# DTW alignment: whole-chunk decision matrices on GpSimd instead of VectorE pieces and ScalarE copies

### What is the reference?

```python
r = d_ij + jnp.minimum(jnp.minimum(up, left), diag)
...
cd = jnp.where((i > 0) & (j > 0), R[jnp.maximum(i - 1, 0), jnp.maximum(j - 1, 0)], BIG)
cu = jnp.where(i > 0, R[jnp.maximum(i - 1, 0), j], BIG)
cl = jnp.where(j > 0, R[i, jnp.maximum(j - 1, 0)], BIG)
choice = jnp.argmin(jnp.stack([cd, cu, cl]))
ni = jnp.where(choice <= 1, i - 1, i)
nj = jnp.where((choice == 0) | (choice == 2), j - 1, j)
```

### Which lines change?

VectorE keeps only the six pieces of `best` (the minimum of `cu` and `cd`) per chunk, after the scans of slots 1 to 6; the extra pieces between shuffle and scan go. GpSimd runs four instructions per chunk, each over 128 x 528 elements: `down = cd - cu`, `above = (down > 0) * 1024`, `left = best - cl`, `near = (left <= 0)`; the second and the fourth read their f32 input transposed and write f16 into the final matrices. ScalarE's copies and the f16 chunk buffers go. GpSimd waits for `freed` (signalled in the first slot of the next chunk) and for `coded` (after the sixth piece), and VectorE waits for `lefted` in slot 14 of each chunk.

```diff
--- before.py
+++ after.py
@@ -281,8 +281,7 @@
         step = [sb(f"dist_chunk{i}", [P, CH, RB], F32) for i in range(2)]
         m = sb("m", [P, 2 * CH, RB], F32)
         best = sb("best", [P, CH, RB], F32)
-        kept_n = [sb(f"chunk_near{i}", [P, CH, RB], F16) for i in range(2)]
-        kept_a = [sb(f"chunk_above{i}", [P, CH, RB], F16) for i in range(2)]
+        down, left = sb("less_down", [P, CH, RB], F32), sb("less_left", [P, CH, RB], F32)
         loaded = [sem(f"dist_loaded{i}") for i in range(2)]
         freed = [sem(f"dist_freed{i}") for i in range(2)]
         minned = [sem(f"minned{i}") for i in range(2)]
@@ -299,11 +298,10 @@
         ps_j = es.enter_context(nc.psum_tensor("ps_j", [P, 512], F32))
         squared, normed, jnormed = sem("d_squared"), sem("d_normed"), sem("d_jnormed")
         stored = [sem(f"d_stored{j}") for j in range(len(STORES))]
-        ruled, coded, kept = sem("ruled"), sem("coded"), sem("kept")
+        coded, lowered, raised = sem("coded"), sem("lowered"), sem("raised")
+        lefted, neared = sem("lefted"), sem("neared")
         shift_up = [NBLK - 1] + list(range(NBLK - 1))
         shares = ((0, 3), (3, 3), (6, 3), (9, 3), (12, 2), (14, 2))
-        pieces = [(op, s0, n) for op in range(3) for s0, n in shares]
-        LATE = (5, 9, 13)
         LAST = 2 * CH
         cuts = [(sum(WIDTHS[:q]), sum(WIDTHS[:q + 1])) for q in range(len(WIDTHS))]
 
@@ -348,6 +346,29 @@
                 nc.gpsimd.memset(m[:, :, :], FAR).then_inc(blank, 1)
                 nc.gpsimd.memset(w[:, :, :], FAR).then_inc(blank, 1)
 
+                def wide(t):
+                    return t[:, :, :].rearrange("p s r -> p r s")
+
+                for n in range(NCH + 1):
+                    h = 1 - n % 2
+                    a = h * CH
+                    pool.wait_ge(freed[h], (n + 1) // 2 + 1)
+                    if n:
+                        pool.wait_ge(raised, n)
+                    nc.gpsimd.tensor_tensor(down[:, :, :], w[:, a:a + CH, 0:RB], w[:, a + 1:a + CH + 1, 0:RB],
+                                            ALU.subtract).then_inc(lowered, 1)
+                    pool.wait_ge(lowered, n + 1)
+                    nc.gpsimd.tensor_scalar(above[:, :, n * CH + 1:(n + 1) * CH + 1], wide(down), 0.0, NEVER,
+                                            ALU.is_gt, ALU.mult).then_inc(raised, 1)
+                    pool.wait_ge(coded, n + 1)
+                    if n:
+                        pool.wait_ge(neared, n)
+                    nc.gpsimd.tensor_tensor(left[:, :, :], best[:, :, :], w[:, a:a + CH, 1:PITCH],
+                                            ALU.subtract).then_inc(lefted, 1)
+                    pool.wait_ge(lefted, n + 1)
+                    nc.gpsimd.tensor_scalar(near[:, :, n * CH:(n + 1) * CH], wide(left), 0.0, None,
+                                            ALU.is_le).then_inc(neared, 1)
+
             @block.tensor
             def _(pe):
 
@@ -396,16 +417,11 @@
 
             @block.vector
             def _(dve):
-                def rule(h, op, s0, n):
+                def lower(h, s0, n):
 
                     a = h * CH + s0
-                    cu, cd, cl = w[:, a + 1:a + n + 1, 0:RB], w[:, a:a + n, 0:RB], w[:, a:a + n, 1:PITCH]
-                    s = slice(s0, s0 + n)
-                    if op == 0:
-                        return nc.vector.tensor_tensor(best[:, s, :], cu, cd, ALU.min)
-                    if op == 1:
-                        return nc.vector.tensor_tensor(kept_a[h][:, s, :], cd, cu, ALU.is_gt)
-                    return nc.vector.tensor_tensor(kept_n[h][:, s, :], best[:, s, :], cl, ALU.is_le)
+                    return nc.vector.tensor_tensor(best[:, s0:s0 + n, :], w[:, a + 1:a + n + 1, 0:RB],
+                                                   w[:, a:a + n, 0:RB], ALU.min)
 
                 for b in range(B):
                     src = xnT[:, :, b * S:(b + 1) * S]
@@ -427,12 +443,16 @@
                         h, s = u // CH, u % CH
                         src, dst = (u if u else LAST), u + 1
                         if s == 0:
-                            todo = list(pieces)
+                            todo = list(shares)
 
                             if h == 1:
                                 dve.wait_ge(scanned[0], CH)
+                                dve.wait_ge(wrapped, 1)
                             dve.wait_ge(loaded[h], it * 16 + 16)
                         else:
+                            if s == CH - 2:
+
+                                dve.wait_ge(lefted, it * 2 + h + 1)
                             dve.wait_ge(scanned[h], s)
                         if u == 0:
                             dve.wait_ge(scanned[1], CH)
@@ -443,8 +463,6 @@
                         far = (u - 1) % (2 * CH) + 1
                         nc.vector.stream_shuffle(w[:, nxt + 1, 0:1], w[:, far, RB:PITCH],
                                                  shift_up).then_inc(passed[nxt // CH], 1)
-                        if s in LATE:
-                            rule(1 - h, *todo.pop(0))
                         dve.wait_ge(minned[h], s + 1)
                         dve.wait_ge(passed[h], s + 1)
                         nc.vector.tensor_tensor_scan(w[:, dst, 1:PITCH], m[:, u, :], step[h][:, s, :],
@@ -457,44 +475,22 @@
                             nc.vector.nop().then_inc(freed[1 - h], 1)
                             for x in (minned[1 - h], scanned[1 - h], passed[1 - h]):
                                 dve.sem_clear(x)
-                        if s >= 1:
-                            if s == 1:
-
-                                dve.wait_ge(kept, it * 2 + h + 1)
-                                if h == 1:
-                                    dve.wait_ge(wrapped, 1)
-                            if len(todo) == len(shares):
-
-                                dve.wait_ge(ruled, it * 2 + h + 1)
-                            i = rule(1 - h, *todo.pop(0))
-                            if len(todo) == 2 * len(shares):
-                                i.then_inc(ruled, 1)
+                        if s >= 1 and todo:
+                            i = lower(1 - h, *todo.pop(0))
                             if not todo:
                                 i.then_inc(coded, 1)
                     assert not todo
                     dve.sem_clear(wrapped)
 
                 dve.wait_ge(scanned[1], CH)
-                dve.wait_ge(coded, NCH)
-                dve.wait_ge(kept, NCH + 1)
-                rule(1, 0, 0, CH).then_inc(ruled, 1)
-                rule(1, 1, 0, CH)
-                dve.wait_ge(ruled, NCH + 1)
-                rule(1, 2, 0, CH).then_inc(coded, 1)
+                nc.vector.nop().then_inc(freed[1], 1)
+                dve.wait_ge(lefted, NCH)
+                lower(1, 0, CH).then_inc(coded, 1)
 
             @block.scalar
             def _(act):
-                nc.scalar.nop().then_inc(kept, 2)
                 act.wait_ge(normed, 1)
                 nc.scalar.copy(rows_j[:, :], ps_j[0:B, :]).then_inc(jnormed, 1)
-
-                def keep(buf, at):
-
-                    nc.scalar.copy(near[:, :, bass.ds(at, CH)],
-                                   kept_n[buf][:, :, :].rearrange("p s r -> p r s"))
-                    nc.scalar.activation(above[:, :, bass.ds(at + 1, CH)],
-                                         kept_a[buf][:, :, :].rearrange("p s r -> p r s"), ACT.Copy,
-                                         scale=NEVER).then_inc(kept, 1)
 
                 def store(q):
                     act.wait_ge(rooted, RB + 4 * q)
@@ -541,10 +537,6 @@
                 prepare(-1)
                 for n in range(NCH):
                     prepare(n)
-                    act.wait_ge(coded, n + 1)
-                    keep(1 - n % 2, n * CH)
-                act.wait_ge(coded, NCH + 1)
-                keep(1, NCH * CH)
 
 
 def backtrack(nc, d, near, above, spans, x_sb, y_sb, ident, identb, ctxT, keys_d, values_d, hT_d):
```

### Where does the old version spend its time?

The page is one execution under the profiler, slowest core; times in us unless marked ns, Lnnn a source line. Parts: engine busy times, 40 slices in busy tenths (PEclk is TensorE's granted clock), DMA queues, the critical chain, the costliest instruction groups (busy, mean ns, idle before and its releaser), DMA issues. The chain is left out here.

```text
span 2204.1 us, 36396 instructions
## 1 busy us (share of the span) xinstructions
PE 1648.6 (75%) x11708; PEld 922.3 (42%) x11772; DVE 1519.5 (69%) x6575; ACT 952.3 (43%) x1836; POOL 163.7 (7%) x234
## 2 busy tenths in 40 slices
PE   5865600099573898888389996599999999994998
PEld 3543400035262555554256665233434333323565
DVE  5699999899783777886213410687787777734897
ACT  1444432254411565566122221166666666662332
POOL 3000000000031001112300001210200000000000
PEclk9966555599795899999689998599999999997999
DMA  3211110134204000000053423522323132001000
GB/s 118 78 55 56 65 64 27 31 124 185 75 22 174 11 11 1 20 11 21 23 178 120 138 69 99 115 53 53 64 48 68 25 68 41 9 1 40 4 16 19
DMA packets 92421, 132.25 MB, mean 60 GB/s; under 512 B 12104, under 2 KB 69634, under 8 KB 90846
## 3 DMA queue, kind: packets, MB, share of 16 engines
q1 hardware_dynamic: 84020, 109.79, 17.7%
q10 hardware_dynamic: 5168, 12.85, 1.6%
q0 software_dynamic: 3072, 7.53, 1.2%
HBM read 87.60 MB, written 43.40 MB: 59 GB/s over the span
## 5 line engine op out<-in xcount | busy, mean ns | idle before, releaser
L1447 ACT ACTIVATE xam_exp<-xam_s 128x512 f32<-128x512 f32 x512 | 300.2, 598 | 182.1 <-PE xam_s L1308 133.9
L1274 PE MATMUL xam_s<-xa_kT,xa_qT 96*128 96x512 bf16 x512 | 201.9, 396 | 30.4 <-DVE xam_max L1371 25.1
L1371 DVE CUSTOM_DVE_ANT_0 xam_junk<-xam_s,xa_mask_q 128x512 bf16<-128x512 f32 x256 | 170.3, 688 | 67.5 <-PE xam_s L1274 67.3
L1371 DVE CUSTOM_DVE_ANT_0 xam_junk<-xam_s,xf_mask_q 128x512 bf16<-128x512 f32 x256 | 169.5, 688 | 59.5 <-PE xam_s L1274 58.3
L1305 PE MATMUL xam_s<-xa_qT,xa_kT 99*128 99x512 bf16 x512 | 196.0, 383 | 10.6 <-ACT xam_exp L1447 10.3
L1308 PE MATMUL xam_s<-xa_mask_k,identb 128*128 128x512 bf16 x454 | 172.6, 380 | 0.0
L450 DVE TENSOR_TENSOR_SCAN cost<-m,cost,dist_chunk 128x33 f32<-128x33 f32 x576 | 163.9, 285 | 0.1
L1371 DVE CUSTOM_DVE_ANT_0 l0m_junk<-l0m_s,l_tri_q 128x128 bf16<-128x128 f32 (+3 forms) x256 | 121.8, 486 | 60.1 <-PE l0m_s L1274 58.0
L368 PE MATMUL ps_d<-xnT,ctxT 128*32 128x112 f32 (+4 forms) x3168 | 102.0, 299 | 76.0 <-ACT x_sb L518 39.4
L1447 ACT ACTIVATE l0m_exp<-l0m_s 128x512 f32<-128x512 f32 (+3 forms) x256 | 105.9, 439 | 79.6 <-PE l0m_s L1308 77.8
L926 PE MATMUL ps_e<-near,start_terms 128*128 128x512 f16 x66 | 19.7, 299 | 160.9 <-DMA lag<-c_lag 160.9
(11 more groups left out here) (341 smaller groups left out, 3464.6 us busy)
## 6 DMA issues: line engine op xcount, KB each, us to landing
exw_w<-L_ffn_W SPq DMA_DIRECT2D x16, 1024.0 KB, 7.6
xa_kT<-keys_d SPq DMA_DIRECT2D x96, 128.0 KB, 4.7
dist_chunk<-dist SPq DMA_DIRECT2D x36, 264.0 KB
values_d<-kv_values SPq DMA_DIRECT2D x16, 512.0 KB, 2.7
xf_mask<-mask_BxSxS_ik SPq DMA_DIRECT2D x8, 1024.0 KB, 8.6
xa_vt<-values_d SPq DMA_DIRECT2D x16, 512.0 KB, 6.6
keys_d<-kv_keys SPq DMA_DIRECT2D x16, 384.0 KB, 2.5
x_sb<-x SPq DMA_DIRECT2D x2, 2048.0 KB, 11.1
```

What stands on the lines that cost most here:

```text
L1274: nc.tensor.matmul(ps1[n % 2][:, 0:w], qT[0:STK, slot(g, h), qt * P:(qt + 1) * P], kT[0:STK, slot(g, h), f * 512:f * 512 + w], start=True, ...
L1371: nc.vector.tensor_tensor_reduce(junk[:, n % NJ, 0:w], ps1[n % 2][:, 0:w], heads.bias_q(g, qt, f), 1.0, NEG * 4, ALU.add, ALU.max, mx[:, g ...
L1447: nc.scalar.activation(ebuf[at % NE][:, q0:512], ps2[at % 2][:, q0:512], ACT.Exp).then_inc(exped, 1)
```

### How fast was the old version?

| what | before |
|---|---|
| median of 3 runs | 2210.26 us (2201.91 to 2211.8) |
| profiled execution, its time / its span | 2205.85 us / 2204.1 us |
| scans of the sweep (L450), first and last start | 83.5 us and 429.9 us, x576 |
| scan, minimum (L439), shuffle (L444), mean | 285 ns, 189 ns, 151 ns |
| pieces L405, L407, L408 of 128x99, mean, x144 each | 236, 242, 242 ns |
| the same of 128x66, x72 each | 210, 202, 202 ns |
| ScalarE's copies L493 and L495, x37 each | 1.08 us and 1.10 us |
| busy in the window 84 to 430 us (346 us) | VectorE 339.05, ScalarE 123.38, TensorE 122.92, GpSimd 0.00 us |
| last scan to the first work of backtracking | 429.9 us to 434.7 us |

### What was predicted before the run?

VectorE's chain of minimum, shuffle and scan was taken to bound the sweep. 2210 - 36 (fewer pieces) + 130 (blocking by GpSimd) = 2304 us, put at 2298 us for blocking under shuffle and slack; range 2215 to 2345 us.

### What happened to the run time?

New time over old: 1.0513, so slower.

The changed kernel takes 2322.3 us (median of 4 runs, 2318.51 to 2326.0) against 2207.91 us (4 runs) for the kernel before: ratio 1.0513, 95% interval 1.0491 to 1.0535, so about 114 us slower. The span of the profiled execution went from 2204.1 to 2316.3 us.

A forecast was written before the change was run, and what follows sets the result against it.

The forecast's parts named there:

- What bounds the stage: In the sweep, VectorE's chain of minimum, shuffle and scan sets the time: 576 slots fill 346 us, other engines wait.
- The blocking: In the sweep, GpSimd's four instructions per chunk hold up VectorE's two-input chain: 3.6 us per chunk, 130 us in all.
- priced at 1.0 us: Each GpSimd instruction over 528 elements takes about 1.0 us, some 4 us per chunk, from 1.87 us for 1024 elements.
- for nearly its length: Each GpSimd instruction holds up VectorE's minimum and scan chain for nearly its duration, about 0.9 us each.
- the gain: Pieces removed from VectorE's chain save about 1.0 us per chunk, 36 us over 36 chunks.
- three extra pieces: Removing those between shuffle and scan on VectorE saves 3 x 0.10 = 0.3 us per chunk.
- nine slots: Slots losing the piece after their scan save an estimated 0.05 to 0.1 us each, 0.7 us per chunk.
- The tail: After the last scan, four dependent GpSimd instructions of about 1 us take as long as the old tail.
- slack: Some blocking falls under the shuffle and under slack in the sweep, lowering the forecast from 2304 to 2298 us.
- The way to the other side: Full-precision two-input VectorE instructions do not block against GpSimd; full 1.0 us per chunk gained, 2175 us; chance of faster 0.17.

### Why was the prediction right in direction and size, and which term was not?

**The main cause.** The sweep of the cost matrix is a chain on VectorE of 576 steps (slots) with a minimum, a shuffle and a scan in each, 16 slots to a chunk. Each GpSimd instruction that reads SBUF holds up one VectorE instruction beside it, mostly a scan or a minimum with two inputs in SBUF, and costs the chain 0.8 to 0.9 us. There are four per chunk and 36 chunks. With the four turned into fills, every wait and place kept, the sweep took 333.0 us instead of 458.2 us and the kernel 2194.91 us instead of 2322.3 us: 125 us of blocking, against 13 us that VectorE gains by its fewer pieces (the comparisons that it did between the steps of the chain).

**What bounds the stage** was read rightly: VectorE was busy for 339 of the sweep's 346 us. When it was held, nearly all of it went into the sweep: against the kernel with fills, the scans, minima and copies of the changed kernel took 122 us longer together, and the sweep 125 us.

**The blocking** was forecast from two places of the trace of before, where VectorE's instructions took five times their length (1.8 instead of 0.35 us) beside GpSimd's squares and a tiny GpSimd instruction lasted until a two-input VectorE instruction ended. In the first place the held instructions had one input tensor; that minimum and scan, with two, would be held alike was an inference, which came true. It was put at 3.6 us per chunk, 130 us; measured, 125.2 us, 3.5 us per chunk. Of the 144 instructions held, 72 were scans, 54 minima and 18 a single-input f32 copy. The Trainium skill, page "SBUF — State Buffer", section "Who interferes with whom", says that a VectorE instruction with two SBUF inputs contends with a GpSimd instruction that reads SBUF and not with one that only writes it. The runs agree: no scan above 290 ns beside fills, against 1295 ns beside reading instructions, and none above 289 ns once one of the scan's inputs lay in PSUM.

**How it came to that size** was partly luck. All four GpSimd instructions were priced at 1.0 us, 4 us per chunk, from squares of 1024 elements that took 1.87 us each. The subtractions did take 1.13 and 1.20 us, but the comparisons, which read f32 transposed and write f16, took 2.55 and 2.04 us, 6.9 us per chunk in all. Had each held VectorE for nearly its length, as the prediction's step said (0.9 us for each microsecond), the sweep would have grown by 6.9 x 0.9 x 36 = 224 us. A comparison held it for about as long as a subtraction did: with the comparisons alone the sweep took 398.9 us, 0.92 us each over the kernel with fills; with the subtractions alone 391.8 us, 0.82 us each. The same page of the Trainium skill, section "SBUF: two separate sides", says that the one that starts first keeps the shared pair of ports for its whole instruction; here the trace differs (a scan of 1.19 us beside the first half of a comparison of 2.53 us, then instructions of normal length beside the rest), and the measurement decides. So the step "for nearly its length" failed for the comparisons, and the two errors, their length and what of it counts, cancelled each other.

**The term that was mis-sized is the gain.** It was put at 1.0 us per chunk, 36 us: 0.3 us for the three extra pieces between shuffle and scan, and 0.7 us for nine slots that lose the piece behind their scan. Measured with the blocking taken away (but for the 18 copies, which fills still stretch to 0.46 us): 13.4 us, 0.37 us per chunk. The nine slots gave almost nothing. In the kernel before, the next minimum started 0.32 us after the scan with a piece of 66 elements between them:

```profile
246.15 0.18 DVE L439 TENSOR_TENSOR m<-cost 128x33 f32<-128x33 f32 x1
...
246.37 0.28 DVE L450 TENSOR_TENSOR_SCAN cost<-m,cost,dist_chunk 128x33 f32<-128x33 f32 x1
246.57 0.20 DVE L408 TENSOR_TENSOR chunk_near<-best,cost 128x66 f16<-128x66 f32 x1
246.69 0.19 DVE L439 TENSOR_TENSOR m<-cost 128x33 f32<-128x33 f32 x1
```

With nothing between them it starts 0.32 us after the scan too, and the slot takes 0.55 us, where the slot above took 0.54. So a piece of 66 elements was free, and one of 99 elements cost 0.02 to 0.03 us. And the new wait for GpSimd before slot 14 costs 0.07 us per chunk even where it is long met (0.39 us from scan to minimum instead of 0.32), as in the kernel with fills:

```profile
244.01 0.28 DVE L464 TENSOR_TENSOR_SCAN cost<-m,cost,dist_chunk 128x33 f32<-128x33 f32 x1
244.40 0.19 DVE L455 TENSOR_TENSOR m<-cost 128x33 f32<-128x33 f32 x1
```

**The tail** was put at its old length. From the last scan to the backtracking it grew from 4.8 us (429.9 to 434.7) to 8.3 us (542.2 to 550.5), since the two comparisons take 2.87 and 2.03 us there:

```profile
542.70 1.67 DVE L423 TENSOR_TENSOR best<-cost 128x528 f32<-128x528 f32 x1 [0.16 <-DVE cost L468]
543.89 2.87 POOL L361 TENSOR_SCALAR above<-less_down 128x528 f16<-128x528 f32 x1
```

The holding seems to go both ways here, which no run tested by itself. VectorE's two-input minimum of 528 elements takes 1.67 us beside GpSimd's subtraction, where it took 0.71 us in the kernel before, and the comparison that starts 0.5 us before that minimum ends takes 2.87 us instead of 2.55.

Together: -13.4 + 125.2 + 3.5 = +115 us, where 112 us were measured between the two profiled spans and 114 us between the medians; in the spans, the part behind the alignment's sweep and tail was 3.6 us shorter in the changed kernel, for which no cause was looked for. The forecast's sum was -36 + 130, less some 6 us for slack. The gain too large by 23 us and the tail too short by 3.5 us are nearly the whole of the 24 us by which the forecast of 2298 us lay under the measured time; the kernel before measured 2 us less than the sum assumed.

**The way to the other side**, that two-input instructions in f32 would not be blocked (2175 us), did not happen; and even with no blocking the change is worth 12 us only (2194.91 us with fills against 2206.85 us for the kernel before), not 36.

### What carries over to other kernels?

Before moving work to an idle GpSimd, look at what the critical engine runs beside it: if VectorE's chain has two SBUF inputs per instruction, each GpSimd instruction that reads SBUF is paid for on that chain. Here each one over 528 elements cost 0.82 to 0.92 us, whether it lasted 1.1 or 2.5 us, so the number of reading instructions was a better guide than GpSimd's busy time; how the price goes with the number of elements was not measured. A small piece that VectorE does while it would wait for its own last result was nearly free (0 to 0.03 us), so taking it away gains nearly nothing; measure the slot without it first. Work already on ScalarE, as the transposing copies were, did not hold the chain up: in the kernel before no scan of the sweep took more than 290 ns and no minimum more than 199 ns, with some 70 such copies beside them.

### What did the runs show of the hardware?

- A GpSimd comparison over 128x528 that read transposed f32 and wrote f16 took 2.55 us (with a multiply) or 2.04 us, and held VectorE's two-input instructions only for about its first 1.1 us. That this is its reading, and the rest its writing, is inferred; no run separated the two inside one instruction.
- GpSimd's fills, 0.54 to 0.60 us, left two-input instructions alone (the longest scan took 290 ns) but not a single-input f32 copy of 128x34. The copy lines of the kernel before, of the changed kernel and of the kernel with fills, in that order (min/median/max ns):

```profile
L454 DVE COPY cost<-cost x18: 155/157/159, 83.7 to 411.7; 128x34 f32<-128x34 f32 x18
```

```profile
L472 DVE COPY cost<-cost x18: 1069/1078/1099, 84.2 to 517.9; 128x34 f32<-128x34 f32 x18
```

```profile
L468 DVE COPY cost<-cost x18: 457/457/474, 88.2 to 403.6; 128x34 f32<-128x34 f32 x18
```

  Beside the fills this is 18 x 0.3 = 5 us more of VectorE's busy time, but it shows that the two forms collide with GpSimd in different ways.
- Whichever of VectorE's next two-input instructions arrives takes the wait: freeing the scan alone, by putting one of its inputs in PSUM, gave back 20.7 of 125 us.
